# Half of U's low parts on GpSimd instead of VectorE, with a new stage order, in a graph-network kernel

### What does this kernel compute?

```python
def euler_step(h, _):                       # layer 0, 8 steps
    ax = jnp.einsum('nm,bmd->bnd', adj_mx, h)
    f = alph * 0.5 * (ax - h) + h @ w_eff - h + x0
    return (h + dt * f, None)
...
adaptive = jax.nn.softmax(jax.nn.relu(node_vec1 @ node_vec2), axis=1)
outputs = [x]                               # layer 1
for adj in (support0, support1, adaptive):
    x1 = _conv(x, adj)                      # x times the row sums of adj
    outputs.append(x1)
    for _ in range(2, ORDER + 1):
        x1 = _conv(x1, adj)
        outputs.append(x1)
out = jnp.concatenate(outputs, axis=2) @ W + b
...
x = _layernorm(x + L0(x, adj, ...), axis=-1)
x = _layernorm(x + L1(x, adj, adj, ...), axis=-1)
```

### Which lines change?

U's low blocks of tiles 2 and 3 of every group are made by GpSimd and counted by a semaphore of their own, u_late; those of tiles 0 and 1 stay with VectorE. ORDER is replaced as a whole; the lines shown are of the start and of group 4. ScalarE's first mix waits for the coefficients in addition.

```diff
-        u_high, u_low, base_full = map(sem, ("u_high", "u_low", "base_full"))
+        u_high, u_low, u_late, base_full = map(sem, ("u_high", "u_low", "u_late", "base_full"))
...
-                 ("A3@PE", 0), ("th@POOL", 0, 2), ("A3@PE", 1), ("th@POOL", 0, 3), ("splitx@POOL", 0),
-                 ("splitx@POOL", 1), ("tf", 0), ("A3@PE", 2), ("A3@PE", 3), ("R@PE", 0, 0), ("R@PE", 0, 1),
-                 ("splitxT@POOL", 1), ("tf", 1), ("splitx@ACT+DVE+POOL", 2), ("ts", 1), ("splitxT@ACT", 0),
...
+                 ("A2e", 2), ("A2e", 3), ("th@ACT", 0, 0), ("splitxT@ACT", 0), ("th@ACT", 0, 1), ("y2", 0),
+                 ("A3@PE+ACT", 0), ("y2@PE+ACT", 1), ("A3@PE+ACT", 1), ("th@ACT", 0, 2), ("splitx@DVE+SP", 2),
...
+                 ("A3", 2), ("Ul@POOL", 0, 0), ("Ah@POOL", 2), ("Ah@POOL", 3), ("ts", 0), ("splitxT@POOL", 0),
+                 ("th@POOL", 0, 0), ("splitx@POOL", 0), ("th@POOL", 0, 1), ("th@POOL", 0, 2), ("th@POOL", 0, 3),
+                 ("splitx@POOL", 1), ("splitxT", 1), ("splitx@POOL", 2), ("A3", 3), ("R", 0, 0), ("R", 0, 1),
+                 ("tf", 0), ("tf", 1), ("ts", 1), ("nv@ACT",), ("R@ACT", 0, 2), ("vec@PE",), ("R@PE", 0, 2),
...
+                 ("sq2", 3, 3), ("O1", 4, 0), ("Ul", 4, 0), ("W@POOL", 3, 2, 0), ("splitxT@POOL", 10),
+                 ("out@DVE", 3, 2), ("W@POOL", 3, 3, 0), ("Yl", 5, 0), ("O1@PE+DVE", 4, 1), ("Ul", 4, 1),
+                 ("O1@PE+DVE", 4, 2), ("O1@PE", 4, 3), ("out@SP", 3, 3), ("O2@PE", 4, 0), ("O2@PE", 4, 1),
+                 ("R@PE", 10, 0), ("T@PE", 4, 0), ("splitxT@ACT+POOL", 11), ("Yh", 5, 1), ("O1@ACT", 4, 1),
+                 ("Yl", 5, 1), ("Ul", 4, 2), ("O1@DVE", 4, 3), ("ss2@DVE", 3, 3), ("Ul", 4, 3), ("O2@DVE", 4, 0),
...
             def mix(g, u, half):
                 at = w_at[("W", g, u, half)]
+                if at == 0:
+                    act.wait_ge(coef_done, 1)
                 if last_unit(g, u):
                     act.wait_ge(tail_made, 1)
                 else:
...
+            def u_split(g, t):
+                if t >= 2:
+                    pool.wait_ge(u_high, NT * g + t + 1)
+                    nc.gpsimd.tensor_tensor(U[1][:, t, 0:GB * D], flat(Z1[:, t, :, :]), f32(U[0][:, t, 0:GB * D]),
+                                            ALU.subtract).then_inc(u_late, 1)
+
...
-                 "splitxT": split_xT, "Yl": seven_low, "base": base, "hb": h_bias})
+                 "splitxT": split_xT, "Yl": seven_low, "Ul": u_split, "base": base, "hb": h_bias})
...
             def u_split(g, t):
-                dve.wait_ge(u_high, NT * g + t + 1)
-                v.tensor_tensor(U[1][:, t, 0:GB * D], flat(Z1[:, t, :, :]), f32(U[0][:, t, 0:GB * D]),
-                                ALU.subtract).then_inc(u_low, 1)
+                if t < 2:
+                    dve.wait_ge(u_high, NT * g + t + 1)
+                    v.tensor_tensor(U[1][:, t, 0:GB * D], flat(Z1[:, t, :, :]), f32(U[0][:, t, 0:GB * D]),
+                                    ALU.subtract).then_inc(u_low, 1)
...
                         if u == 0:
-                            pe.wait_ge(u_low, NT * g + kt + 1)
+                            if kt < 2:
+                                pe.wait_ge(u_low, 2 * g + kt + 1)
+                            else:
+                                pe.wait_ge(u_late, 2 * g + kt - 1)
```

More of the change, by code:

```diff
@@ L214, in graph_resnorm_kernel @@
         L = G - 1
-        ORDER = [("gate",), ("ATd", 0), ("wT",), ("AT", 0), ("ATd", 1), ("C1@PE",), ("yf", 0), ("C2@PE",), ("yf", 1),
-                 ("Ah@POOL", 0), ("C34@PE",), ("yf", 2), ("Ah@POOL", 1), ("C58@PE",), ("yf", 3), ("yf", 4),
-                 ("Ah@POOL", 2), ("splitx@ACT+DVE", 0), ("C1@ACT",), ("AT", 1), ("C2@ACT",), ("ATd", 2), ("ATd", 3),
[3 rows of a table removed]
[L221 to L224, removed]
-                 ("A3@PE", 0), ("th@POOL", 0, 2), ("A3@PE", 1), ("th@POOL", 0, 3), ("splitx@POOL", 0),
-                 ("splitx@POOL", 1), ("tf", 0), ("A3@PE", 2), ("A3@PE", 3), ("R@PE", 0, 0), ("R@PE", 0, 1),
-                 ("splitxT@POOL", 1), ("tf", 1), ("splitx@ACT+DVE+POOL", 2), ("ts", 1), ("splitxT@ACT", 0),
[L228 to L249, removed]
[6 rows of a table removed]
[L256 to L261, removed]
[4 rows of a table removed]
[L266 to L270, removed]
[3 rows of a table removed]
-                 ("T@DVE", 1, 2), ("R@DVE", 4, 2), ("ss2@DVE", 1, 0), ("W", 1, 1, 0), ("R@ACT", 4, 2),
-                 ("sd1@ACT", 1, 2), ("Yh", 2, 3), ("nr2", 1, 0), ("T@PE+ACT", 1, 2), ("R", 4, 3), ("ss2@ACT", 1, 0),
-                 ("ss2@DVE", 1, 1), ("out@DVE", 1, 0), ("nr2", 1, 1), ("out@DVE", 1, 1), ("Y@PE+DVE", 3, 0),
-                 ("R@ACT+DVE", 5, 0), ("Y@ACT", 3, 0), ("sq2", 1, 1), ("out@ACT", 1, 0), ("ss2@ACT", 1, 1),
-                 ("Y@PE", 3, 1), ("R@PE", 5, 0), ("W", 1, 2, 0), ("Y@DVE", 3, 1), ("Y@PE+DVE", 3, 2), ("R@ACT", 5, 1),
-                 ("Y@ACT", 3, 1), ("out@ACT", 1, 1), ("sq1", 1, 3), ("Y@ACT", 3, 2), ("T@PE+DVE", 1, 3),
-                 ("ss2@DVE", 1, 2), ("R@PE", 5, 1), ("ss1@DVE", 1, 3), ("R@DVE", 5, 1), ("nr2", 1, 2),
-                 ("sd1@DVE", 1, 3), ("Y@ACT+DVE", 3, 3), ("T@ACT", 1, 3), ("R@PE+DVE", 5, 2), ("Y@PE", 3, 3),
-                 ("Y@ACT", 3, 4), ("Y@ACT", 3, 5), ("sq2", 1, 2), ("ss2@ACT", 1, 2), ("Yh", 3, 0),
-                 ("splitxT@POOL+SP", 6), ("px@SP", 3), ("out@SP", 1, 1), ("out@SP", 1, 2), ("Y@ACT", 3, 6),
[5 rows of a table removed]
-                 ("ss1@DVE", 2, 0), ("O2", 2, 1), ("R@PE", 6, 0), ("T@PE+DVE", 2, 0), ("R@DVE", 6, 0),
[9 rows of a table removed]
-                 ("ss2@DVE", 2, 1), ("out@DVE", 2, 0), ("nr2", 2, 1), ("Y@DVE", 4, 0), ("R@PE+ACT", 7, 0),
-                 ("Y@PE+ACT", 4, 0), ("Y", 4, 1), ("sq2", 2, 1), ("out@DVE", 2, 1), ("Y", 4, 2), ("ss2@ACT", 2, 1),
-                 ("out@ACT", 2, 0), ("out@ACT", 2, 1), ("R@DVE", 7, 0), ("W", 2, 2, 0), ("ss1@DVE", 2, 3),
-                 ("T", 2, 3), ("ss1@ACT", 2, 3), ("R@ACT+DVE", 7, 1), ("sd1@ACT", 2, 3), ("Y@PE+DVE", 4, 3),
-                 ("sd1@DVE", 2, 3), ("R@PE", 7, 1), ("R", 7, 2), ("sq2", 2, 2), ("Yh", 4, 0), ("ss2@DVE", 2, 2),
-                 ("Y@PE+DVE", 4, 4), ("out@SP", 2, 2), ("splitxT", 8), ("Y@ACT", 4, 3), ("ss2@ACT", 2, 2),
-                 ("Y@ACT", 4, 4), ("Yl", 4, 0), ("Y@ACT", 4, 5), ("Y@ACT", 4, 6), ("R@ACT", 7, 3), ("W", 2, 3, 0),
-                 ("nr2", 2, 2), ("sq2", 2, 3), ("R@PE+DVE", 7, 3), ("Y@PE+DVE", 4, 5), ("Y@PE+DVE", 4, 6),
[8 rows of a table removed]
-                 ("R@PE+ACT", 8, 1), ("out@ACT", 2, 2), ("O2", 3, 3), ("ss1@DVE", 3, 2), ("T@ACT+DVE", 3, 1),
[4 rows of a table removed]
-                 ("out@ACT", 3, 0), ("T@ACT+DVE", 3, 3), ("out@DVE", 3, 0), ("sd1@DVE", 3, 3), ("ss2@DVE", 3, 1),
[3 rows of a table removed]
-                 ("splitxT", 10), ("out@SP", 3, 0), ("Yl", 5, 0), ("R@PE+ACT", 9, 2), ("Y@PE", 5, 1), ("Y@PE", 5, 2),
-                 ("Y@DVE", 5, 3), ("Y@DVE", 5, 4), ("R@DVE", 9, 2), ("out@DVE", 3, 1), ("out@DVE", 3, 2),
-                 ("W", 3, 3, 0), ("Y@PE+ACT", 5, 3), ("Y@PE+ACT", 5, 4), ("Yh", 5, 0), ("R@PE+ACT", 9, 3),
[5 rows of a table removed]
-                 ("T@ACT+DVE", 4, 0), ("sq1", 4, 0), ("ss1@DVE", 4, 0), ("out@DVE+SP", 3, 3), ("R@PE+ACT", 10, 0),
[7 rows of a table removed]
-                 ("nr2", 4, 1), ("Y@DVE", 6, 0), ("T", 4, 3), ("Y@ACT", 6, 1), ("Y@ACT", 6, 2), ("R@ACT", 11, 0),
-                 ("ss1@ACT", 4, 3), ("out@ACT", 4, 0), ("sd1@ACT", 4, 3), ("Y@ACT", 6, 3), ("Y@ACT", 6, 4),
-                 ("sq2", 4, 1), ("R@ACT", 11, 1), ("ss2@ACT", 4, 1), ("W", 4, 2, 0), ("R@PE+DVE", 11, 1),
-                 ("Y@PE+DVE", 6, 1), ("Y@DVE", 6, 2), ("out@DVE", 4, 1), ("ss2@DVE", 4, 2), ("R@PE+DVE", 11, 2),
-                 ("nr2", 4, 2), ("Y@PE", 6, 2), ("Y@DVE", 6, 3), ("Y@DVE", 6, 4), ("splitxT@POOL+SP", 12),
-                 ("Yl", 6, 0), ("Y@ACT", 6, 5), ("Y@ACT", 6, 6), ("sq2", 4, 2), ("R@ACT", 11, 2), ("out@ACT", 4, 1),
[5 rows of a table removed]
-                 ("out@SP", 4, 3), ("T@PE+DVE", 5, 0), ("ss1@DVE", 5, 0), ("out@DVE", 4, 2), ("nr2", 4, 3),
-                 ("T@DVE", 5, 1), ("out@DVE", 4, 3), ("ss1@DVE", 5, 1), ("O2", 5, 2), ("sd1@DVE", 5, 0),
-                 ("O2@PE", 5, 3), ("T@PE", 5, 1), ("R@PE", 12, 0), ("out@SP", 5, 0), ("W@PE+DVE", 5, 0, 0),
-                 ("ss1@DVE", 5, 2), ("O2@DVE", 5, 3), ("T@DVE", 5, 2), ("R@DVE", 12, 0), ("sd1@DVE", 5, 1),
-                 ("ss2@DVE", 5, 0), ("R@DVE", 12, 1), ("Y@PE+DVE", 7, 0), ("nr2", 5, 0), ("R@PE", 12, 1),
-                 ("T@PE", 5, 2), ("px@ACT+POOL", 7), ("T@ACT", 5, 0), ("sq1", 5, 0), ("ss1@ACT", 5, 0), ("sq1", 5, 1),
-                 ("T@ACT", 5, 1), ("ss1@ACT", 5, 1), ("ps", 7), ("Yh", 6, 3), ("sd1@ACT", 5, 0), ("sd1@ACT", 5, 1),
-                 ("out@ACT", 4, 3), ("sq1", 5, 2), ("R@ACT", 12, 0), ("W@ACT+POOL", 5, 0, 0), ("T@ACT", 5, 2),
-                 ("sq2", 5, 0), ("ss1@ACT", 5, 2), ("R@ACT", 12, 1), ("ss2@ACT", 5, 0), ("sq1", 5, 3),
```

(13 more changed lines are left out.)

118 lines of the change are left out of this document (added), and 161 rows, old and new, of the table ORDER.

### What did one profiled run look like?

One profiled execution on the slowest core, in us unless ns is written; L12 is line 12 of the kernel. 1 busy time (PEld: TensorE's weight loads), 2 busy tenths in 40 slices (PEclk: granted clock), 3 DMA queues, 4 the chain that ended last, 5 costly groups with the idle time before them and its releaser, 6 DMA issues.

```text
span 396.7 us, 7120 instructions
## 1 busy us (share of the span) xinstructions
PE 381.8 (96%) x2309; PEld 347.9 (88%) x2309; DVE 292.2 (74%) x914; ACT 200.5 (51%) x614; POOL 215.0 (54%) x259
## 2 busy tenths in 40 slices
...
GB/s 233 163 108 1 0 28 132 55 0 1 2 13 42 40 15 13 105 57 41 27 1 1 15 122 0 93 55 16 1 53 15 14 15 15 15 15 14 15 27 54
DMA packets 16573, 16.18 MB, mean 41 GB/s; under 512 B 1756, under 2 KB 11228, under 8 KB 16536
## 3 DMA queue, kind: packets, MB, share of 16 engines
...
## 4 chain that ended last, share of the span: by engine, by line
PE 86%; POOL 5%; DVE 4%; issue 3%; ACT 2%; DVEq 0%; ACTq 0%; POOLq 0%
PE left L466 13%; PE left L468 13%; PE left L467 13%; PE right_pair L466 8%; PE right_pair L468 8%; PE right_pair L467 8%; PE wide L466 4%; PE wide L468 3%; PE wide L467 3%; PE turn L1587 2%; PE tail L468 2%; PE tail L467 2%; PE tail L466 2%; PE wide L1349 1%; POOL sums_lo L901 1%
## 5 line engine op out<-in xcount | busy, mean ns | idle before, releaser
L942 POOL TENSOR_TENSOR adapt<-adapt 128x256 f32<-128x256 f32 x32 | 23.7, 739 | 73.2 <-ACT adapt L760 73.2
L919 POOL TENSOR_TENSOR y12T_lo<-full,y12T_hi 128x256 fp32r<-128x256 f32 x48 | 35.7, 767 | 15.5 <-ACT y12T_hi L687 15.5
L468 PE MATMUL right_pair<-R_hi,y12T_lo 128*128 128x384 f32 x128 | 43.1, 336 | 0.0
L466 PE MATMUL right_pair<-R_hi,y12T_hi 128*128 128x384 f32 x128 | 43.0, 336 | 0.0
L467 PE MATMUL right_pair<-R_lo,y12T_hi 128*128 128x384 f32 x128 | 43.0, 336 | 0.0
L466 PE MATMUL left<-U_hi,A3T_hi 128*128 128x256 f32 (+1 forms) x128 | 37.8, 296 | 1.0 <-DVE U_lo L1182 1.0
L911 POOL TENSOR_TENSOR y0T_lo<-xt_in,y0T_hi 128x512 fp32r<-128x512 f32 x16 | 20.7, 1296 | 32.4 <-ACT y0T_hi L694 32.4
L466 PE MATMUL left<-Z_hi,A3T_hi 128*128 128x256 f32 (+1 forms) x128 | 36.2, 283 | 0.6 <-DVE y12T_lo L1149 0.6
L709 ACT ACTIVATE Z_hi<-right_pair 128x128 fp32r<-128x128 f32 x64 | 17.4, 271 | 37.6 <-PE right_pair L468 37.5
L468 PE MATMUL left<-U_hi,A3T_lo 128*128 128x256 f32 (+1 forms) x128 | 36.1, 282 | 0.0
L467 PE MATMUL left<-U_lo,A3T_hi 128*128 128x256 f32 (+1 forms) x128 | 36.0, 281 | 0.0
...
## 6 DMA issues: line engine op xcount, KB each, us to landing
...
```

The costliest lines, as they stand in the source:

```text
L466: pe.matmul(bank, weights[0], moving[0], start=first, stop=False)
L468: return pe.matmul(bank, weights[1], moving[0], start=False, stop=last)
L919: last = nc.gpsimd.tensor_tensor(y12T[1][:, b, i, nodes], full[:, slot, i, :], f32(y12T[0][:, b, i, nodes]), ALU.subtract)
L942: nc.gpsimd.tensor_tensor(parts[:, 0, :, :], parts[:, 0, :, :], parts[:, 1, :, :], ALU.add).then_inc(adapt_sum, 1)
```

### How long did it take before?

| | before |
|---|---|
| median of 3 runs | 398.78 us |
| profiled execution, its own time | 398.51 us |
| its span in the profile | 396.7 us |
| TensorE (PE) busy | 381.8 us, 96% |
| VectorE (DVE) busy | 292.2 us, 74% |
| ScalarE (ACT) busy | 200.5 us, 51% |
| GpSimd (POOL) busy | 215.0 us, 54% |
| TensorE's share of the chain that ended last | 86% |
| granted TensorE clock, mean | 0.989 |
| TensorE busy in 0 to 20, 40 to 60 and 60 to 80 us | 18.24, 18.48 and 19.38 us |
| TensorE busy in 120 to 160 and 240 to 280 us | 40.00 and 39.99 us |
| TensorE busy in 380 us to the end | 7.58 us |

### What did the forecast say?

The prediction took TensorE, busy 381.8 of 396.7 us, to bound the kernel. It summed -1.5 (Z_lo wait), -0.5 (U_lo waits) and +0.5 (GpSimd's blocks) to -1.5 us, so 397.3 us, range 394.6 to 402.0.

### Did it help?

Change in run time: -0.34%.

The changed kernel takes 397.04 us (median of 5 runs, 396.90 to 397.89) against 398.70 us before in the same session (5 runs, 398.39 to 399.36). The ratio is 0.9966 with a 95% interval of 0.9954 to 0.9977: 1.66 us less by the medians.

A forecast was written before the change was run, and what follows sets the result against it.

The forecast's parts named there:

- an order can give back little: Whole kernel: of 14.9 us without TensorE, 9.4 lie in the last 17; waits at other engines are 1.5 and 1.0 us.
- The start gives 1.5 us: Start: splitxT 1 goes ahead of GpSimd's two sums of 2.4 us, so TensorE's 1.5 us wait for Z_lo goes.
- GpSimd's block ends at the same moment as VectorE's: Group at 257 us: GpSimd done near 259.2, no loss; 0.1 to 0.3 us lost in last groups, about 0.5 in all.
- Half of the U_lo waits: TensorE's waits for U_lo, 1.0 us in all: half of them, 0.5 us, counted as gone.
- The way to the other side: Six groups: y12T_lo late behind moved work, 0.6 us each, plus 0.5, no start gain: 402.9 us; chance of slower 0.37.

### Why was the prediction right in its time and wrong in its parts?

The forecast was 397.3 us and the measured time 397.04, but that nearness is luck: the forecast was 1.5 us won in the start and 0.5 won from the waits for U's low blocks, less 0.5 lost in GpSimd's blocks. The start won nothing that stands out from run to run, and the gain came from terms that were not in the sum or had another size.

The main cause of the measured gain is that TensorE no longer waits for blocks that VectorE makes late because GpSimd runs beside it. Before, it waited 0.62 us for y12T_lo, which empties a bank, at 77.65 us and 0.41 us for U_lo, U's low part, at 86.47 (both in group 0), and 0.55 us for U_lo at 175.40 (group 2); after, these waits are gone. With the new order only up to group 0's first mix (107 us) the kernel took 397.40 us, against 398.46 before, 1.1 less. With group 0's low blocks of tiles 2 and 3 on GpSimd besides, it took 396.81 (0.6 less, the intervals overlap), and with the change kept up to about 290 us, and the order and blocks of before from there, 395.65 (a further 1.2 less). The whole change takes 397.04, so its part behind 290 us costs 1.4.

- **TensorE bounds the kernel, and an order can give back little.** Right: it is busy 96% of the span before and after, and the change moved the time by 0.34%. Of its idle time, 9.1 us lie in the last 16.7 us of before, not 9.4.
- **The start gives 1.5 us, as the wait for Z_lo goes with the second transposed image ahead of GpSimd's sums.** Wrong. The wait stayed at 1.2 us in every kernel with the new start; five kernels with it lost 4.9 to 5.8 us in the start, three with the old one 5.3 to 5.5. I had followed the chain of work back to those sums and taken a stage on the chain for the cause of the wait. Z_lo stands on VectorE behind hT_lo, 32x512, which took 2.77 us before and 2.78 after, both times beside GpSimd's work on `full`; the change left that as it was. That GpSimd holds it is argued, as no run has it alone; y12T_lo, with as many columns and one input in PSUM, takes 0.69 us.
- **GpSimd's block ends at the same moment as VectorE's, and costs 0.5 us in all, in the last groups.** Right about the places it looked at, wrong in the total. TensorE's pauses in the 24 multiplies of the second product's first two units (distances over 0.05 us above the median) went from 0.36 to 0.28 us in group 4 (the 0.22 us read there was idle time of the weight loads; the multiply behind came 0.18 late), and from 0.08 to 0.28 or 0.29 in each of groups 1, 6 and 7. But they fell from 1.01 to 0.52 in group 0 and from 0.89 to 0.27 in group 2, and in all eight from 3.1 to 2.5: a gain of 0.6, not a loss of 0.5. The reckoning let GpSimd start when U_hi ended, at 258.33 us, though its y12T_lo ran to 258.94; and it left out that a block on GpSimd, with x_lo behind it, can no longer be held on VectorE. The place decides: with the old order and the blocks alone moved, the kernel took 402.45 us, 4.0 more than before, because GpSimd comes to them late; with the new order and no block moved it took 400.39, 1.9 more, as the wait of group 2 goes but others come in groups 1, 3 and 5. Neither part as a whole gains by itself; together they gain 1.66.
- **Half of the U_lo waits, 0.5 us, go.** The whole 1.0 us of that row went. These are pauses of the item above, so the two terms together, nothing in the forecast, came to a gain of 0.6.
- **Group 0's other waits** were not in the sum at all: of TensorE's waits for other engines the forecast left out, among others, 0.6 us for y12T_lo, which went, and 1.5 for a tile of the start, which stayed. Before, VectorE came to y12T_lo behind two operations on 128x16 that took 0.74 and 1.22 us beside GpSimd; in the new order they take 0.17 each, with GpSimd idle. With the new order up to group 0's first mix, lost time in group 0 fell from 5.1 to 4.1 us; with the two blocks on GpSimd besides, to 3.2, as VectorE then empties a bank of the second product in time (a wait of 0.54 us).
- **The way to the other side, 0.6 us lost in each of six groups as y12T_lo comes late behind the moved work.** It did not come that way in groups 1 to 4. But groups 5 to 7 do lose, 3.0 us instead of 1.1; the largest pause there, 0.45 us, is held VectorE work ahead of a mix, not a late y12T_lo. With the new order and no moved block these groups lose 2.3 us: the order is the larger part of it, and the blocks' own 0.2 in each of groups 6 and 7 is some of the rest.

No run moved the stages ahead of y12T_lo alone: that they make 0.6 of the 1.1 us is read from the wait, which is in the three kernels with the old order there and in none of the five with the new. Nor were the blocks tried at other places under the old order, so the 4.0 us are the price of those places.
